# A fourth landing buffer for raw weights, taken from the dynamic DMA scratch, with new order strings for stage A

### What is the reference?

```python
def block_quant(v, m_bits, bk):
    *lead, K = v.shape
    vb = v.reshape(*lead, K // bk, bk)
    amax = jnp.max(jnp.abs(vb), axis=-1, keepdims=True)
    tiny = jnp.asarray(2.0 ** (-126), v.dtype)
    e = jnp.floor(jnp.log2(jnp.maximum(amax, tiny)))
    scale = jnp.exp2(e - m_bits)
    q = jnp.round(vb / scale) * scale
    return q.reshape(v.shape)

def lowprec_linear(x, w, b, m_bits, bk):
    return jnp.einsum('bsk,nk->bsn', block_quant(x, m_bits, bk), block_quant(w, m_bits, bk)) + b

# attention: summary = mean of each 64-token chunk of layernorm(x)
q, k, v = x @ Wq + bq, summary @ Wk + bk, summary @ Wv + bv
scores = jnp.where(chunk_end <= position, q @ k.T / 8, -jnp.inf)
x = x + softmax(scores) @ v @ Wo + bo
# feed-forward: 1024 -> 4096 -> 1024
h = gelu(lowprec_linear(layernorm(x), w_fc, b_fc, 3, 32), approximate=False)
x = x + lowprec_linear(h, w_proj, b_proj, 3, 32)
```

### What was edited?

`wst` gets a fourth buffer of 8 KB per partition, at BASE - 8192. The scratch in which descriptors of dynamic DMAs are kept gives up that memory: it is now 8192 bytes. Every count modulo 3 becomes one modulo 4: the load of block n waits for the add step of block n - 4 instead of n - 3. The three old places change their numbers, and the transpose that lands in the memory of one of them waits for block 28 instead of 29. The order strings of all five engines are replaced; those of TensorE, VectorE and ScalarE are cut here.

```diff
--- before.py
+++ after.py
@@ -30,6 +30,7 @@
 KT = 8
 NE = 32
 NSTEP = 24
+NWST = 4
 
 FEAT = np.array([32 * (f % 32) + f // 32 for f in range(D)])
 HIDN = np.array([32 * (r % 128) + r // 128 for r in range(HID)])
@@ -119,32 +120,32 @@
 
 ORDERS = {
     "sync": (
-        "JJJJmuuuumuuuPuuPumuPuuumuuuuuPuPuumuuuuumuuPPPuumuuuuuPuuPuPmmumumumPunPPPPumnnmumnnPPmnPnPPPnP"
-        "P"
+        "JJJJmuJuuumuuPuPuuumumPPPuuuuuuuuuuumuPPPPumuuuumuuuuPuuuuuuummumumPPPumPPPPPunmmPPunPPPnnnmmPnn"
+        "n"
     ),
     "gpsimd": (
-        "gWWWfWWWgfWgWWWWfWWfgWfPgfgPffPgffWPWgPfPWfPWgffPgffPggkgkgPggqggggppgPgPPgPPgxPkkPxpkPzpPpPzzPP"
-        "PppzpzpPPpPzzPpzzPpppPzzzPPPpppp"
+        "gWWWffffggWWWWffPfWWWWWgggffffgffggPPWWWPPPPfPPgffWggggkkWWggqgggpPgggPPPPxggpkPxkppkzzpPzPpppPP"
+        "PzzzpPpPPPPPpzPPpPzzPpzpzPPzpppp"
     ),
...
@@ -157,7 +158,7 @@
 
 
 def build_nc():
-    nc = bass.Bass("TRN2", target_bir_lowering=False)
+    nc = bass.Bass("TRN2", target_bir_lowering=False, dynamic_dma_scratch_size=8192)
 
     def ext(name, shape, dt=F32):
         return nc.dram_tensor(name, shape, dt, kind="ExternalInput").ap()
@@ -223,7 +224,7 @@
 
 
 
-    wst = [at(f"wst{i}", [128, 2048], F32, o) for i, o in enumerate((R3, R3 + 8192, R3 + 61696))]
+    wst = [at(f"wst{i}", [128, 2048], F32, o) for i, o in enumerate((R3 + 61696, R3, R3 + 8192, BASE - 8192))]
     uq = [at(f"uq{i}", [128, 2048], BF16, R3 + 16384 + 4096 * i) for i in range(2)]
     gat = [at(f"gat{i}", [128, 4, 256], BF16, o) for i, o in
            enumerate((R1 + 59904, R1 + 61952, R3 + 16384, R3 + 20480))]
@@ -390,7 +391,7 @@
 
 
         s_ident, s_bias, s_cm, s_pat = sem("ident"), sem("bias"), sem("cm"), sem("pat")
-        s_wst, s_uq, s_gat = sems("wst", 3), sems("uq", 2), sems("gat", 4)
+        s_wst, s_uq, s_gat = sems("wst", NWST), sems("uq", 2), sems("gat", 4)
         s_xr, s_xs, s_xa, s_xm = sems("xr", 4), sems("xs", 5), sems("xa", 4), sems("xm", 4)
         s_WA, s_WB, s_brow, s_sel = sem("WA"), sem("WB"), sem("brow"), sems("sel", 2)
         s_xt, s_xq, s_wp = sem("xt"), sems("xq", 2), sems("wp", 4)
@@ -429,14 +430,14 @@
 
             def load_job(n):
                 kind, i = JOBS[n]
-                if n >= 3:
-                    E.wait_ge(s_round, add_done(n - 3))
-                E.dma_start(out=wst[n % 3], in_=(wfc_blocks if kind == "fc" else wpj_blocks)[i]).then_inc(s_wst[n % 3], 16)
+                if n >= NWST:
+                    E.wait_ge(s_round, add_done(n - NWST))
+                E.dma_start(out=wst[n % NWST], in_=(wfc_blocks if kind == "fc" else wpj_blocks)[i]).then_inc(s_wst[n % NWST], 16)
 
             def first_loads():
                 E.dma_start(out=pats.rearrange("p a c -> p (a c)"), in_=pat_in).then_inc(s_pat, 16)
                 yield
-                for n in range(3):
+                for n in range(NWST):
                     load_job(n)
                     yield
 
@@ -455,8 +456,8 @@
 
             def rounded():
                 for n, (kind, i) in enumerate(JOBS):
-                    if n + 3 < len(JOBS):
-                        load_job(n + 3)
+                    if n + NWST < len(JOBS):
+                        load_job(n + NWST)
                         yield
                     if kind == "pj":
                         E.dma_start(out=wpq_blocks[i], in_=uq[i % 2])._wait_ge(s_round, round_done(n)).then_inc(s_uq[i % 2], 16)
@@ -474,7 +475,7 @@
                 if g == 0:
                     E.wait_ge(s_apply, 16)
                 elif g == 1:
-                    E.wait_ge(s_round, add_done(29))
+                    E.wait_ge(s_round, add_done(28))
                 else:
                     E.wait_ge(s_fc1, NE if g == 2 else NE * g)
                 E.dma_start_transpose(out=xqTs[x2_key(g)][:, :, 128 * u:128 * u + 128],
@@ -1024,7 +1025,7 @@
 
             def rounding():
                 for n, (kind, i) in enumerate(JOBS):
-                    u, k = quant_tile(n), n % 3
+                    u, k = quant_tile(n), n % NWST
                     if kind == "fc":
                         g = gat_of(i)
                         mm, pw, G, E8, Bk = trm[n % 2], gat[g][:, 0], 2, 8, 128
@@ -1319,7 +1320,7 @@
 
             def magnitudes():
                 for n, (kind, i) in enumerate(JOBS):
-                    E.wait_ge(s_wst[n % 3], 16 * (n // 3 + 1))
+                    E.wait_ge(s_wst[n % NWST], 16 * (n // NWST + 1))
                     if kind == "fc":
                         u = wfcT[:, 2 * i:2 * i + 2].rearrange("p t j c -> p (t j c)")
                         if i == 7:
@@ -1329,7 +1330,7 @@
                         u = uq[i % 2]
                         if i >= 2:
                             E.wait_ge(s_uq[i % 2], 16 * (i // 2))
-                    E.activation(out=u, in_=wst[n % 3].bitcast(BF16)[:, 1::2], func=ACT.Abs, scale=16.0
+                    E.activation(out=u, in_=wst[n % NWST].bitcast(BF16)[:, 1::2], func=ACT.Abs, scale=16.0
                                  ).then_inc(s_abs, 1)
                     yield
```

More of the change, by code:

```diff
@@ L121 @@
     "sync": (
-        "JJJJmuuuumuuuPuuPumuPuuumuuuuuPuPuumuuuuumuuPPPuumuuuuuPuuPuPmmumumumPunPPPPumnnmumnnPPmnPnPPPnP"
-        "P"
+        "JJJJmuJuuumuuPuPuuumumPPPuuuuuuuuuuumuPPPPumuuuumuuuuPuuuuuuummumumPPPumPPPPPunmmPPunPPPnnnmmPnn"
+        "n"
     ),
     "gpsimd": (
-        "gWWWfWWWgfWgWWWWfWWfgWfPgfgPffPgffWPWgPfPWfPWgffPgffPggkgkgPggqggggppgPgPPgPPgxPkkPxpkPzpPpPzzPP"
-        "PppzpzpPPpPzzPpzzPpppPzzzPPPpppp"
+        "gWWWffffggWWWWffPfWWWWWgggffffgffggPPWWWPPPPfPPgffWggggkkWWggqgggpPgggPPPPxggpkPxkppkzzpPzPpppPP"
+        "PzzzpPpPPPPPpzPPpPzzPpzpzPPzpppp"
     ),
     "tensor": (
-        "oooooogooqqgqqqqoqoogoogoqooqqooqoqqqgoqqoooogqqqgooooqqqgogoooqqqkqqgqgqqkgkqkqkkgkgxxyxgkkgyky"
-        "kxyykxykykkyxygxkkykgxygkykkgykxgkyykxkggkykgkyxkykykxyykkyyxkyykxkyxykkxkykykyxykkyykxppyxypyxy"
-        "pyyxpxyypxypyxyypyxyppyxpyxyyppyyxpyxypypxypxyppypyyxppypyyppAApApApppAppAAAAAAAAAAAAAAAAAAAAAAA"
+        "oooogooooqqqgqqqqqggooooooooqqqooqqoqqqoggooooqqqqqqqooookqkkoogooggqqkqkqqkggqqqkgxxgyggkkyxkky"
+        "kyykkgxyxyykgxgkkkxyyygykykxygkgxykkyykxkkkyyxykygxyyxkkyxgkxgyykkxyykkykyykxkyxykykykyxxkykkyyx"
+        "pyypxxyypppyyxpppyyxpyyxppyxypxyypxyypypxpxyyppypyyxpyyppypppppppAAApAAApAApAAAAAAAAAAAAAAAAAAAA"
         "AAAA"
@@ L135 @@
     "vector": (
[L136 to L141, removed]
+        "amaacmmaaacemummmmauamemmmuuaauauumcauuuucemaaemmmaaaccaaaceacmmmmcuuucuuaaamuueaucmmeacmemmmmua"
+        "aauamauemammccmmmmmmemmmuuauuuuaaaaeeuaauuucuuukkmuaccaaaucemammmueauaummmkmmuaaauukeucaakammeem"
+        "mmcuuuacmmcaaaemmcckmmamkkceemmmuuackmmaauckaumckcuukeacuuuuemmemaccuuuuauummmmmkueuukaakycckkym"
+        "akecacymmmkkekammmkmyauccukyckcaueaacaakccuyaueuuemckkmmkymkeumkuukumkyayckacmaymmmkkkuyauccmkem"
+        "emmmuuukkyukkymmmkkykmmkmmykmuykyuuukmuukukukuukmummymmuumyuyupuumuupuuypuuummmpppymmypypzpmuypn"
+        "ypuunymuynnnppupppypuuuypmmnnpynynnpppppmuupumununnnuppnzzpuuuuuuupnpppnnnnAAAAAAAAAAAAAAA"
     ),
     "scalar": (
[L144 to L147, removed]
+        "bvvbbddfvbbhfddffhhhvvbrrrrddbfbbbfvrrvbdbdrffhhhhvrrddfbbfrvrvbrbrrrbhhddrbffhhrvrrrrddffrvbkrh"
+        "hdrdffdbvdhhbvbddvddrrbbrddbbvrrbdrdbbbvdbdbdrrxddyvxdkkybbyxyyvddybbxddyxbvybbxbydyykybdkbdbdxd"
+        "dbyvyddxyxxbvyyybbxyddyyybxvddxxyyykykxvxyyyyvvxyyxyyyvyxxyyvkyyxvyyxvyxxzvyyyzyxzyyyzzxnyxyzxyy"
+        "yyxxvyyxzzynyyxyyzzzyzzzznAAzAAAAznAAAzAAAzAAAAAAAAAAAAAAAAAAAA"
     ),
```

### What did one profiled run look like?

How to read it: one execution, slowest core, us unless ns; L and a number is a source line. 1 busy time by engine, 2 the same in 40 slices (tenths; PEclk the granted TensorE clock), 3 DMA queues, 4 the chain that set the end, 5 groups by cost and what they waited for, 6 DMA issues and landing times.

```text
span 889.6 us, 13356 instructions; the slowest of 8 cores (882.2 to 889.6 us)
## 1 busy us (share of the span) xinstructions
PE 742.1 (83%) x4833; PEld 421.6 (47%) x4852; DVE 661.9 (74%) x977; ACT 409.1 (46%) x662; POOL 81.4 (9%) x129
## 2 busy tenths in 40 slices
PE   0006579784788879898998999999999999999998
PEld 0002234331333333333585768486684866848645
DVE  0556676677598988888699989779597795975841
ACT  0318879663876546866663425052250522504200
POOL 5001111011110000111100000010000100001010
PEclk9999899895675758999999999999999999999999
DMA  8998989879965496798797213042140421303041
GB/s 199 222 253 225 255 218 228 194 216 165 270 127 164 156 222 200 235 273 214 234 244 243 72 24 82 15 72 49 24 78 17 72 48 24 59 14 48 1 86 57
DMA packets 60448, 124.59 MB, mean 140 GB/s; under 512 B 22488, under 2 KB 29024, under 8 KB 56288
## 3 DMA queue, kind: packets, MB, share of 16 engines
q0 software_dynamic: 22384, 54.80, 30.9%
q1 hardware_dynamic: 38000, 68.94, 25.5%
HBM read 112.45 MB, written 25.17 MB: 155 GB/s over the span
## 4 chain that ended last, share of the span: by engine, by line
PE 62%; DVE 12%; DMA 11%; issue 6%; ACT 4%; SPq 3%; DVEq 0%; ACTq 0%
PE psX L874 11%; PE psY L874 11%; PE psOT L847 11%; PE psS L847 6%; PE psV L847 6%; DMA wst<-wfc_in 5%; DMA gat<-gat 5%; PE psY L689 3%; SPq L452 3%; PE psX L645 2%; DVE nmf L1076 2%; PE psY L847 1%; PE psX L820 1%; DVE wfcT L1046 1%; DVE uq L1046 1%
## 5 line engine op out<-in xcount | busy, mean ns | idle before, releaser
L874 PE MATMUL psX<-wpT,hq 128*128 128x512 bf16 x448 | 136.9, 381 | 3.1 <-DVE hq L1194 3.1
L874 PE MATMUL psY<-wpT,hq 128*128 128x512 bf16 x448 | 136.9, 381 | 0.0
L1158 DVE TENSOR_REDUCE hpart<-h 128x256 f32<-128x1024 f32 x56 | 108.0, 1929 | 7.8 <-ACT h L1427 6.9
L1427 ACT ACTIVATE h<-psV,bfc 128x256 f32<-128x256 f32 x56 | 26.5, 473 | 189.1 <-PE psV L847 168.0
L847 PE MATMUL psOT<-xqT,wfcT 128*128 128x256 bf16 x896 | 107.0, 273 | 0.0
L847 PEld LDWEIGHTS psOT<-xqT,wfcT 128*128 128x128 bf16 x896 | 87.6, 98 | 10.2
L645 PE MATMUL psX<-lnb,pats 128*32 128x512 bf16 x38 | 13.2, 473 | 83.7 <-ACT lnb L1298 83.7
L1193 DVE TENSOR_TENSOR hq<-h,hM 128x1024 bf16<-128x1024 f32 x64 | 78.0, 1218 | 1.8 <-DVE hM L1175 1.8
L1427 ACT ACTIVATE h<-psOT,bfc 128x256 f32<-128x256 f32 x112 | 52.8, 473 | 38.5 <-PE psOT L847 38.5
L874 PEld LDWEIGHTS psX<-wpT,hq 128*128 128x128 bf16 x448 | 44.0, 98 | 55.2 <-issue 4.4
L874 PEld LDWEIGHTS psY<-wpT,hq 128*128 128x128 bf16 x448 | 44.0, 98 | 53.3 <-issue 1.1
(11 more groups left out here) (169 smaller groups left out, 1261.1 us busy)
## 6 DMA issues: line engine op xcount, KB each, us to landing
wst<-wfc_in SPq DMA_DIRECT2D x16, 1024.0 KB, 7.8
wst<-wpj_in SPq DMA_DIRECT2D x16, 1024.0 KB, 9.2
xs<-xoth POOLq DMA_DIRECT2D x24, 512.0 KB, 8.0
xr<-xown POOLq DMA_DIRECT2D x16, 512.0 KB, 6.7
wpq_scr<-uq SPq DMA_DIRECT2D x16, 512.0 KB, 8.0
xt<-y SPq DMA_DIRECT2D x16, 512.0 KB, 3.6
wpT<-wpq_scr SPq DMA_DIRECT2D x16, 512.0 KB, 6.2
y<-ob POOLq DMA_DIRECT2D x28, 256.0 KB, 5.3
```

The lines of the kernel that those rows point to most:

```text
L874: return E.matmul(ps.rearrange("p (c n) -> p c n", n=64), hq[(8 * g + e // 4) % 12][:, e % 4, 128 * u:128 * u + 128], wpT[:, 8 * hf:8 * hf ...
L1158: E.tensor_reduce(out=dst, in_=h_of(g)[:, 4 * c:4 * c + 4, :].rearrange("p e t -> p t e"), axis=AXX, op=ALU.max, apply_absolute_value=True ...
L1427: E.activation(out=h[:, e, :], in_=fbank[e % 4][:, 0:256], func=ACT.Gelu, bias=bfc[:, e:e + 1])._wait_ge(s_fc1, NE * of + e + 1).then_inc( ...
```

### How long did it take before?

| what | value |
|---|---|
| time, median of 3 runs | 895.21 us (893.39 to 897.47) |
| profiled execution, span of the slowest core (core 2) | 889.6 us |
| spans of the 8 cores | 882.2 to 889.6 us |
| TensorE busy | 742.1 us (83%) |
| VectorE busy | 661.9 us (74%) |
| ScalarE busy | 409.1 us (46%) |
| GpSimd busy | 81.4 us (9%) |
| moved by DMA | 124.59 MB, mean 140 GB/s |
| queue of GpSimd's DMAs (software dynamic) | 22,384 packets, 54.80 MB |
| queue of SyncE's DMAs (hardware dynamic) | 38,000 packets, 68.94 MB |

### Did it help?

The edit cost 0.74% of the run time.

| | before | changed |
|---|---|---|
| median, us (lowest to highest) | 894.3 (892.41 to 897.47) | 901.53 (899.09 to 903.6) |
| ratio, 95% interval | | 1.0074 (1.0045 to 1.0104) |
| span of the profiled execution, median of 8 cores, us | 885.6 | 891.6 |

The kernel became slower by 0.7%. The forecast was faster, 886 us. All of it is lost in stage A: from the last GELU of the first token group on, the median core needs 423.6 us before and 423.7 after.

What follows compares the result with a forecast made beforehand. DMA was taken to bound 40 to 120 and 200 to 240 us, VectorE nearly full from 240, TensorE from 400. Gains of 5 and 4 us, reordering neutral: 895.2 - 9 gives 886 us, range 872 to 902.

Steps and rivals of the forecast that it cites:

- reordering is neutral: All five engines' order strings: rewriting them taken as neutral on average, since the gathers, 7 to 8 us of chain each, remain.
- At most 28.8 us can go, 9 us will: Raw-load waits after 42, 215 and 359 us: fourth buffer removes at most 28.8 us; 5 plus 4 us counted as gained.
- single wait of 20.6 us: ScalarE ahead of the fc blocks: 20.6 of 27.8 us idle is one wait, taken to be the first.
- the 10.60 and 10.01 us of the chain: Raw-load landings after 42 and 215 us, where DMA is full: a quarter of 20.6 us, or 5 us, gained.
- The first load stays: Kernel start: the 15.64 us of chain is the first load and is not removed.
- DMA limits the early stretches: From 40 to 120 us DMA engines are the limit (share 0.94 and 0.96), again from 200 to 240 us (0.99).
- nothing changes after the first group's last GELU: From 400 us on: TensorE is busy for 480.75 of 490 us and nothing there is touched.
- The rival of 906 us: First 400 us: new orders delay gathers and own tiles by about 10 us in two places, giving 906 us; slower 0.23.
- a smaller scratch that makes GpSimd wait: Part of the 906 us case: with less scratch, GpSimd waits for room for descriptors; no separate size given.

### Why was the prediction wrong?

**Main cause.** The new order strings cost the time; the buffer does not. Four buffers and the smaller scratch under the old strings took 891.31 us, ratio 0.9976 (0.9954 to 0.9999) to the kernel before; with the new strings the same memory took 901.53 us, ratio 1.0074 (1.0045 to 1.0104). That is about 1% for the strings, with four buffers; the new strings on three buffers were not run.

**The step that failed: "reordering is neutral".** The prediction took the rewriting of five strings as zero on average and summed only the waits for raw loads (1 MB blocks of feed-forward weights that are still to be rounded), 9 us. The strings cost about 9 us (0.98% of 894), as much as the whole sum and with the other sign. They put rounding ahead: VectorE's add, the first rounding step, of the 12th raw block came at 165.9 us instead of 184.4, that of the 18th at 235.6 us instead of 264.6. This lead bought nothing; at the 24th block it was gone (341.1 us against 339.3). What the projection of the attention waits for came later: the first value rows (chunk summaries times the 2 MB of value weights) 6.5 us (232.9 against 226.4), the last ones, with which the projection starts, 14.2 us (355.5 against 341.3). The last GELU of the first group of 256 tokens came 5.7 us later (467.5 against 461.8), and the rest of the kernel took as long as before (423.6 and 423.7 us).

**How the lead turned into a loss.** From 200 to 240 us DMA is full (share 1.01, and 0.99 before), and 2 MB of value weights, a gather (a copy between partitions that rounding needs), token loads, raw loads and stores all want it. With raw loads asked for earlier, the value weights took 24.3 us to land instead of 17.2, and TensorE, which follows its string, stood for them (7.5 us on the median core, not at all before). Where the new strings were followed for only 200 us and the old ones afterwards, the late value weights were the whole loss: ratio 1.0072 (1.0049 to 1.0094), and with the raw loads held until the value weights had landed 0.9993 (0.9972 to 1.0014). The Trainium skill, "DMA: Bandwidth & Descriptors", section "Queues, rings and completion order", states that each DMA engine takes turns between the queues that have work, packet by packet. The 17.5 and 24.8 us without and with raw loads on the other queue agree with sharing of that kind.

**What is shown only in part.** In the changed kernel itself the same hold made it worse, 1.0187 (1.0141 to 1.0234): a gather went out right behind the held loads, its pieces took 14.8 to 16.6 us instead of 6.5 to 8.6, and VectorE stood 22.5 us instead of 9.2. With that gather issued first the ratio was 1.0137 (1.0072 to 1.0202): VectorE still stood 8.9 us for it, and ScalarE 11.2 us for a delayed store. So in the changed kernel, keeping the raw loads behind one of these two landings, or behind both, does not win the time back. What fits is the order: its strings place raw steps that wait for DMA ahead of attention steps, and a wait that is taken away is followed by the next. The growth of the delay from 6.5 to 14 us fits it too. Ahead of the statistics of the last token tile the new strings have VectorE do 170 steps of the raw weights, busy for 119.8 us, where the old ones have 154 and 106.9 us (counted in the traces, core 0); it begins with that tile at 296.9 us instead of 281.0 and the last summary is drained at 315.4 us instead of 300.5 (median core). No run moved these steps alone, so this is read from the traces and not tested. The old strings to 200 us and then the new gave 1.0117 (1.0072 to 1.0163), but there the splice itself made the queries end 6.6 us later than before, so that run does not price the part after 200 us. Which letters of which engine cost most stays open.

**"At most 28.8 us can go, 9 us will" was too much as well.** With four buffers under the old strings the raw loads fell from 11.1% to 4.0% of the chain of waits of the first 400 us, some 44 to 16 us, and the time fell by about 2 us. Gathers and stores took their place in the chain (11.6% to 21.7%). Raw block 16, the 17th, was asked for 23 us earlier (189.2 us against 212.6) and added at the same time (252.4 and 253.0 us); between the two stand other steps of the same engine order. The prediction counted a wait as removable because it was the last to end; the waits that ended just before it were not looked up. It also misread a line: ScalarE's single wait of 20.6 us for a raw block was taken for the first block, but it ends at 52.8 us, at the fourth; the first block's wait is another one, of 21.1 us. This does not enter the sum, whose 20.6 us are the 10.60 and 10.01 us of the chain.

**What was right.** The first load stays: it lands at 21.6 us before and after (median core), though the changed kernel's chain stands on a token load there. DMA limits the early stretches (share 0.96 and 0.87 from 40 to 120 us) and the one from 200 us on; nothing changes after the first group's last GELU. The rival of 906 us, delayed gathers and own token tiles under the new orders, named the right culprit, the orders, but not what they did. VectorE's waits for gathers up to 380 us fell from 25.9 to 12.0 us in all (23.1 to 9.7 on the median core), and only the one between 200 and 245 us grew, from 5.6 to 9.2. The own tiles were ahead until 135 us (the 12th at 134.7 us instead of 141.3). Its other part, a smaller scratch that makes GpSimd wait, would have shown in the kernel with four buffers and old strings, which was not slower. The Trainium skill, "SBUF — State Buffer", section "SBUF size: 192, 224, or 256?", counts 16 KiB per partition for this ring of descriptors; here 8192 bytes carried the same 54.80 MB on GpSimd's queue with no loss that was seen, though the scratch was not changed alone.

**A suspect that was cleared.** In the changed kernel GpSimd stood 20.45 us at a table load ahead of the last two token loads. With that load behind them they went out 20 and 8 us earlier, and the time was 901.91 us, the same: VectorE came to those tiles only when its string did.

### What carries over to other kernels?

When engines follow written orders, a new order can be the largest part of a change, as here, and it must be costed by what it puts behind each landing, not set to zero. Ask which chain the end waits for before giving another a lead: here one ran up to 29 us ahead and gave it all back, and the one that mattered fell 14 us behind. A wait in the chain is worth only its distance to the wait that ended before it.

### What did the runs show of the hardware?

A small transfer can suffer more in proportion than a large one from loads beside it. Six gather pieces of 16 to 48 KB took 14.8 to 16.6 us when the first went out 0.4 us behind the second of two raw loads of 1 MB on the same queue, against 6.5 to 8.6 us when the last raw load had gone out 5.3 us before. 2 MB of value weights took 24 us instead of 17 with raw loads beside them on the other queue. Other transfers ran in all four cases.
